# Scoring every head twice, once for the row maxima and once transposed, in both attentions of a four-stage block

### Which function is being tuned?

```python
# x: (16, 512, 256) float32; 16 heads of 16; ffn: 256 -> 704 -> 256 on FP4-rounded operands
x = x + attn_a(layernorm(x))   # own layernorm, RoPE, causal mask; adds its input
x = x + ffn(layernorm(x))
x = x + attn_b(layernorm(x))   # no mask; scores get pos_bias[head, i - j + 511]
x = x + ffn(layernorm(x))
# each attention: softmax(q k^T / 4 [+ bias]) v, then an output projection
```

### What does the change do?

Both attentions are rewritten around chunks of four heads, 128 keys and all queries; a batch element has 16 chunks, and each step handles one. First, 12 steps ahead, TensorE scores 128 queries of the four heads against the keys, and VectorE only takes the row maximum (in b with the bias added in the same pass; in a the mask is added by a small matmul). The maxima are transposed, split into three bf16 parts and moved through DRAM onto three more rows of the q stack, against rows of -1 in the k stack. A second matmul then writes the scores already transposed, maximum subtracted, and no float32 transpose or subtraction of scores is left. In b the bias must be in PSUM before this second matmul adds to it: ScalarE copies it there for three heads of four (`seed`), and four transposing matmuls of bias tiles put it there for the fourth. One exponential covers two heads. The weighing takes one matmul of all queries for each head. ScalarE's two bf16 conversions of each projected item go to GpSimd, the pair swap's DMA issue goes from ScalarE to the sync engine, b's bias table is loaded in one transfer that VectorE and ScalarE wait for, and the hardware loop over batch elements is unrolled. The feed-forward functions are unchanged.

The core of it (replaced functions stand above):

```diff
+TROWS = KROWS + 3
+STACKS = 3
+RES = 4
+PERIOD = (H // G) * NT
+CHUNKS = B * PERIOD
+LEAD = 12
+FIRST_STEP = -36
...
+ACT_SEEDS = (2, 1)
...
+MISC_USES = ((0, 0, "item", 1, 2), (1, 0, "o", -1, 3), (1, 1, "item", 1, 3), (2, 0, "heads", -1, 0),
+             (3, 0, "v", 1, 0), (4, 0, "top", 0, 1), (4, 1, "v", 1, 1), (5, 0, "o", 0, 0), (5, 1, "z", 2, 0),
+             (6, 0, "z", 2, 1), (7, 0, "item", 2, 0), (8, 0, "item", 2, 1), (9, 0, "o", 0, 1),
+             (10, 0, "heads", -1, 1), (11, 0, "out", -1, 0), (12, 0, "top", 1, 0), (13, 0, "o", 0, 2),
+             (14, 0, "out", -1, 1))
...
+        q_stack = [sb(f"q_stack{i}", [TROWS, HT, L], BF16) for i in range(STACKS)]
+        k_stack = [sb(f"k_stack{i}", [TROWS, HT, L], BF16) for i in range(STACKS)]
+        biased = None if rotary else sb("biased", [P, L])
+        probs = sb("probs", [P, 2, G, L])
+        s_ps = [ps(f"s_ps{i}", [P, L]) for i in range(2)]
+        t_ps = [ps(f"t_ps{i}", [P, 2, L]) for i in range(2)]
...
+            def move_tops(n):
+                sp.wait_ge(top_split, n + 1)
+                since(sp, top_loaded[n % 2], 16 * (n // 2))
+                sp.dma_start(tops[n % 2], top_t[:, :, :]).then_inc(top_saved[n % 2], 16)
+                since(sp, turned, 16 * (n - STACKS + 1))
+                sp.wait_ge(top_saved[n % 2], 16 * (n // 2 + 1))
+                sp.dma_start(q_stack[n % STACKS][KROWS:TROWS, :, :].rearrange("a h (t n) -> a (h t) n", n=P),
+                             tops[n % 2].rearrange("r a n -> a r n")).then_inc(top_loaded[n % 2], 16)
...
+            def row_max(s, i):
+                (n, gi, qt), u = chunk(s), unit_of(s, i)
+                heads, keys = packed(qt), keys_of(qt)
+                h = G * gi + i + 1 - heads
+                row = top[:, n % 2, 0:HT * NT].rearrange("p (h t) -> p h t", t=NT)
+                dve.wait_ge(scored, u + 1)
+                if s % 8 == 0 and i == heads - 1:
+                    since(dve, misc_filled, upto("top", (n - 2) // 2, n % 2))
+                if rotary:
+                    dve.tensor_reduce(out=row[:, h:h + heads, qt],
+                                      in_=s_ps[u % 2][:, 0:heads * keys].rearrange("p (h k) -> p h k", h=heads),
+                                      op=ALU.max, axis=AX.X).then_inc(maxed, 1)
+                else:
+                    since(dve, maxed, u)
+                    dve.tensor_tensor_reduce(out=biased[:, :], in0=s_ps[u % 2][:, :],
+                                             in1=table[:, n % 2 * HT + h, P * qt:P * qt + L],
+                                             scale=1.0, scalar=-3.0e38, op0=ALU.add, op1=ALU.max,
+                                             accum_out=row[:, h, qt:qt + 1]).then_inc(maxed, 1)
...
+            def split_tops(n):
+                rows = HT * NT
+                dve.wait_ge(misc_filled, upto("top", n // 2, n % 2))
+                if n:
+                    dve.wait_ge(top_saved[(n - 1) % 2], 16 * ((n - 1) // 2 + 1))
+                dve.tensor_copy(top_t[:, 0, :], misc[0:rows, 0:P]).then_inc(top_hi, 1)
+                dve.wait_ge(top_hi, n + 1)
+                dve.tensor_tensor(top_rest[:, :], misc[0:rows, 0:P], top_t[:, 0, :], ALU.subtract).then_inc(misc_read, 1)
+                dve.wait_ge(misc_read, upto("top", n // 2, n % 2))
+                dve.tensor_copy(top_t[:, 1, :], top_rest[:, :]).then_inc(top_mid, 1)
+                dve.wait_ge(top_mid, n + 1)
+                dve.tensor_tensor(top_t[:, 2, :], top_rest[:, :], top_t[:, 1, :], ALU.subtract).then_inc(top_split, 1)
...
+            def seed(s, pr):
+                n, gi, kt = chunk(s)
+                h = n % 2 * HT + G * gi + 2 * pr
+                act.wait_ge(primed, 1)
+                since(act, probs_ready, 2 * s + pr - 1)
+                hs = ACT_SEEDS[pr]
+                act.activation(t_ps[pr][:, 0:hs, :], table[:, h:h + hs, P * kt:P * kt + L], ACT.Copy)\
+                    .then_inc(seeded, 1)
+            def exps(s, pr):
+                q0 = first_q(chunk(s)[2])
+                act.wait_ge(turned, 2 * s + pr + 1)
+                since(act, weighed, s - 1)
+                act.activation(probs[:, s % 2, 2 * pr:2 * pr + 2, q0:L], t_ps[pr][:, :, q0:L], ACT.Exp,
...
+            for step in range(FIRST_STEP, LAST_STEP):
+                b, r = divmod(step, PERIOD)
+                for pr in range(2):
+                    if 0 <= step < CHUNKS:
+                        exps(step, pr)
+                    if pr == 0:
+                        early(b, r)
+                for pr in range(2):
+                    if not rotary and 0 <= step + 1 < CHUNKS:
+                        seed(step + 1, pr)
+                    if pr == 0:
+                        late(b, r)
...
+            def score(s, i):
+                (n, gi, qt), u = chunk(s), unit_of(s, i)
+                h, keys = G * gi + i, keys_of(qt)
+                place = i % packed(qt)
+                if s % 8 == 0 and i == 0:
+                    pe.wait_ge(stack_loaded[n % STACKS], LOADS * (n // STACKS + 1))
+                if place == 0:
+                    since(pe, maxed, u - 1)
+                ins = pe.matmul(s_ps[u % 2][:, place * keys:(place + 1) * keys],
+                                q_stack[n % STACKS][0:KROWS, h, qt * P:(qt + 1) * P],
+                                k_stack[n % STACKS][0:KROWS, h, 0:keys],
+                                start=(place == 0), stop=not rotary, skip_group_check=True)
+                if rotary:
+                    ins = pe.matmul(s_ps[u % 2][:, (place + 1) * keys - P:(place + 1) * keys], ident_b[:, :], mask[:, :],
+                                    start=False, stop=True, skip_group_check=True)
+                if ends_unit(s, i):
+            def turn(s, pr):
+                n, gi, kt = chunk(s)
+                q0 = first_q(kt)
+                if s % 8 == 0 and pr == 0:
+                    pe.wait_ge(stack_loaded[n % STACKS], LOADS * (n // STACKS + 1))
+                    pe.wait_ge(top_loaded[n % 2], 16 * (n // 2 + 1))
+                since(pe, probs_ready, 2 * s + pr - 1)
+                if not rotary:
+                    pe.wait_ge(seeded, 2 * s + pr + 1)
+                for i in range(2):
+                    h = G * gi + 2 * pr + i
+                    if not rotary and i >= ACT_SEEDS[pr]:
+                        for t in range(NT):
+                            pe.matmul(t_ps[pr][:, i, t * P:(t + 1) * P],
+                                      table[:, n % 2 * HT + h, P * (kt + t):P * (kt + t + 1)], ident[:, :],
+                                      is_transpose=True, start=(t == 0), stop=False, skip_group_check=True)
+                    ins = pe.matmul(t_ps[pr][:, i, q0:L], k_stack[n % STACKS][0:TROWS, h, kt * P:(kt + 1) * P],
+                                    q_stack[n % STACKS][0:TROWS, h, q0:L], start=rotary, stop=not rotary,
+                                    skip_group_check=True)
+                    if rotary:
+                        ins = pe.matmul(t_ps[pr][:, i, q0:q0 + P], ident_b[:, :], mask_t[:, :],
+                                        start=False, stop=True, skip_group_check=True)
+                ins.then_inc(turned, 1)
+            def weigh(s):
+                n, gi, kt = chunk(s)
+                b, g, q0 = s // PERIOD, s % PERIOD // NT, first_q(kt)
+                pe.wait_ge(probs_ready, 2 * s + 2)
+                if s % PERIOD == 0:
+                    pe.wait_ge(misc_read, upto("v", b, 1))
+                if kt == 0:
+                    since(pe, o_copied, s // NT)
+                for j in range(G):
+                    ins = pe.matmul(o_ps[VW * j:VW * (j + 1), q0:L], values[:, b % 2, kt, G * g + j, :],
+                                    probs[:, s % 2, j, q0:L], start=(kt == 0), stop=(kt == NT - 1),
+                                    tile_position=(0, VW * j), skip_group_check=True)
+                ins.then_inc(weighed, 1)
...
+            for step in range(FIRST_STEP, LAST_STEP):
+                b, r = divmod(step, PERIOD)
+                for i in range(G):
+                    if scoring(step):
+                        score(step + LEAD, i)
+                    if i == 0 and 0 <= step < CHUNKS:
+                        turn(step, 0)
+                    if i == 1:
+                        if 0 <= step - 1 < CHUNKS:
+                            weigh(step - 1)
+                        fill_misc(step, 0)
+                    if i == 2 and 0 <= step < CHUNKS:
+                        turn(step, 1)
+                    if i == 3:
+                        fill_misc(step, 1)
...
```

More of the change, by code:

```diff
@@ L234, in attention @@
+        rest = sb("rest", [P, L])
         parts = sb("parts", [P, 2, NPART, L], BF16)
[L235 to L257, removed]
@@ L286, in attention @@
+        weights = WeightStages(sb, sem, *ffn_weights, ident, [t[:, i, :] for t in t_ps for i in range(2)],
```

(253 more changed lines are left out.)

665 lines of the change are left out of this document (194 added, 471 removed).

### What did one profiled run look like?

The page is one execution under the profiler, slowest core; times in us unless marked ns, Lnnn a source line. Parts: engine busy times, 40 slices in busy tenths (PEclk is TensorE's granted clock), DMA queues, the critical chain, the costliest instruction groups (busy, mean ns, idle before and its releaser), DMA issues. The chain is left out here.

```text
span 4223.8 us, 98618 instructions
## 1 busy us (share of the span) xinstructions
PE 3696.7 (88%) x29218; PEld 2455.8 (58%) x29218; DVE 3511.9 (83%) x9546; ACT 2112.2 (50%) x4487; POOL 1236.1 (29%) x1017
## 2 busy tenths in 40 slices
PE   4888888888887888888599999999999997888888
PEld 2555555555554666666366666666666664666666
DVE  7888888888886998998488788888878886999997
ACT  3556656665663222222366666666666663222222
POOL 3333333333331444444211111111111111444443
PEclk8999999999998999999799999999999998999999
DMA  3453353353450111111533332333333220111111
GB/s 96 82 105 81 78 104 78 80 105 75 81 104 21 37 37 37 37 37 37 143 65 70 73 68 57 62 57 68 73 70 66 57 56 22 38 37 37 37 37 35
DMA packets 268210, 268.62 MB, mean 64 GB/s; under 512 B 23760, under 2 KB 257104, under 8 KB 267856
## 3 DMA queue, kind: packets, MB, share of 16 engines
q1 hardware_dynamic: 257616, 247.62, 27.7%
q10 hardware_dynamic: 10240, 16.79, 1.6%
HBM read 163.65 MB, written 83.89 MB: 59 GB/s over the span
## 5 line engine op out<-in xcount | busy, mean ns | idle before, releaser
L597 DVE CUSTOM_DVE_ANT_0 b_biased<-b_s_ps,b_table 128x512 f32<-128x512 f32 x1024 | 692.1, 684 | 195.7 <-PE b_s_ps L851 185.4
L745 ACT ACTIVATE b_probs<-b_t_ps 128x512 f32<-128x512 f32 x1024 | 610.4, 596 | 426.0 <-PE b_t_ps L861 426.0
L861 PE MATMUL b_t_ps<-b_flip,b_shifted 128*128 128x128 f32 x4096 | 634.9, 278 | 0.7 <-DVE b_shifted L608 0.4
L861 PEld LDWEIGHTS b_t_ps<-b_flip,b_shifted 128*128 128x128 f32 x4096 | 527.0, 144 | 117.8 <-DVE b_shifted L608 13.9
L597 DVE CUSTOM_DVE_ANT_0 a_biased<-a_s_ps,a_table 128x128 f32<-128x128 f32 (+3 forms) x1024 | 487.3, 485 | 106.7 <-PE a_s_ps L851 46.5
L745 ACT ACTIVATE a_probs<-a_t_ps 128x128 f32<-128x128 f32 (+3 forms) x1024 | 441.7, 436 | 259.0 <-PE a_t_ps L861 237.9
L861 PE MATMUL a_t_ps<-ident,a_shifted 128*128 128x128 f32 x2560 | 470.9, 283 | 101.1 <-DVE a_shifted L608 95.5
L851 PE MATMUL b_s_ps<-b_k_stack,b_q_stack 96*128 96x512 bf16 x1024 | 404.2, 396 | 76.8 <-issue 52.2
L608 DVE TENSOR_SCALAR b_shifted<-b_biased,b_top 128x512 f32<-128x512 f32 x768 | 429.1, 559 | 3.0 <-PE b_t_ps L861 3.0
L861 PEld LDWEIGHTS a_t_ps<-ident,a_shifted 128*128 128x128 f32 x2560 | 297.4, 142 | 224.1 <-DVE a_shifted L608 121.1
L1349 PE MATMUL f_down<-wd_t,f_h_t 128*128 128x256 f32 x1536 | 421.6, 433 | 5.0 <-DVE f_x_out L1224 3.4
(11 more groups left out here) (161 smaller groups left out, 6222.6 us busy)
## 6 DMA issues: line engine op xcount, KB each, us to landing
qk_parts<-a_parts SPq DMA_DIRECT2D x64, 384.0 KB, 2.7
a_q_stack<-qk_parts SPq DMA_DIRECT2D x192, 128.0 KB, 4.6
a_k_stack<-qk_parts SPq DMA_DIRECT2D x192, 128.0 KB, 4.4
qk_parts<-b_parts SPq DMA_DIRECT2D x64, 384.0 KB, 2.5
b_q_stack<-qk_parts SPq DMA_DIRECT2D x192, 128.0 KB, 4.3
b_k_stack<-qk_parts SPq DMA_DIRECT2D x192, 128.0 KB, 4.6
a_swapped<-a_plain ACTq DMA_DIRECT2D x128, 128.0 KB, 2.1
a_x_in<-in_x SPq DMA_DIRECT2D x16, 512.0 KB, 5.1
```

Of the source, the lines that this page charges most:

```text
L597: dve.tensor_tensor_reduce(out=biased[:, n % RING, 0:keys], in0=s_ps[n % RING][:, 0:keys], in1=table[:, 0 if rotary else head, first:first ...
L745: act.activation(probs[:, u % 2, m % G, 0:keys // P, :], t_ps[m % 2][:, 0:keys].rearrange("p (k q) -> p k q", q=P), ACT.Exp, scale=-1.0 if ...
L861: ins = pe.transpose(t_ps[m % 2][:, k * P:(k + 1) * P], shifted[:, m % RING, k * P:(k + 1) * P], (ident if rotary else flip)[:, :])
```

### How long did it take before?

| What | Value |
|---|---|
| Median time | 4226.48 us |
| Span of the profiled execution | 4223.8 us |
| TensorE (PE) busy | 3696.7 us (88%) |
| VectorE (DVE) busy | 3511.9 us (83%) |
| ScalarE (ACT) busy | 2112.2 us (50%) |
| GpSimd (POOL) busy | 1236.1 us (29%) |
| Attention a, seen in the instructions by stretch | about 0 to 1295 us |
| Attention b | about 2005 to 3525 us |

### Faster or slower?

New time over old: 1.0777, so slower.

The changed kernel takes 4559.94 us (median of 4 runs, 4547.64 to 4563.25): 1.0777 of before, 95% interval 1.0762 to 1.0791. The kernel before took 4227.90 us in four runs beside it, so the changed one is 332 us slower.

What follows compares the result with a forecast made beforehand. The prediction took both attentions to be bound by TensorE, closely followed by VectorE, with b then held by a chain through two in-order engines. Net -240 us in a and -5 in b gave 3985 us, likely between 3860 and 4120.

Steps and rivals of the forecast that it cites:

- b's chain is near 5.5 us a step: Attention b: matmuls, scores, weighing, projection, exponential and seed follow each other through two in-order engines, near 5.5 us a step.
- 16 matmuls of 47 ns: Attention b: weighing's busy work before the change, expected to take about 0.55 us in the changed kernel's chain.
- Projection work, put at 0.6 us: Attention b: projection work as one member of the chain through two in-order engines, 0.6 us.
- ScalarE's terms: Attention b: ScalarE has about 4.2 us a step: two exponentials about 2.05, seeds 1.65, the rest 0.5.
- The 278 ns: Attention b: price of an exponential of 128 columns, growing to 596 ns at 512.
- That saves 0.2 to 0.3 us a step: Attention b: a step near 5.5 us instead of 5.76 saves 0.2 to 0.3 us, 60 us in all.
- A step of a falls from 4.94 to 3.6 us, 240 us net: Attention a: the shorter step saves 340 us over 256 steps, a serial start gives back about 100; net -240.
- 3.3 us of PE's work: Attention a: TensorE's need per four-head step: scorings with mask matmuls 2.1, weighing 0.4, projections and rest 0.8 us.
- some 0.3 us of stalls: Attention a: some stalls on top of TensorE's 3.3 us make a step of 3.6 us.
- a later start: Attention a: a serial start (first preparation, weights, 12 steps of maxima only) gives back about 100 us.
- The later start takes most of b's gain: Attention b: the later start takes most of the 60 us saved in the steps, leaving net -5.
- The strongest way to slower: b's chain 6.3 us, waiting on VectorE's maxima; a held at 4.8 by GpSimd's splits and stack loads; about 4330 us.

### Why was the prediction wrong?

The prediction was 3985 us with 3860 to 4120 as its range and a 0.91 chance of faster; the kernel takes 4560 us, 1.0777 of before. Attention a was to gain 240 us and lost 21; attention b was to gain 5 and lost some 315. A step below is one chunk of four heads, 128 keys and all queries; an attention has 256.

**The main cause of the loss.** In attention b the bias copy for a step's first pair of heads stands behind the second exponential of the step before in ScalarE's queue, though it needs only the first exponential. PE waits for it, and its own queue holds weighing and projection work between the two pairs. With that one copy moved ahead of the exponential, and nothing else changed, the kernel took 4141.2 us: 419 us less than the changed kernel's 4559.9, and 2.0% less than before. A step of b went from 6.61 to 5.00 us; before the change it took 5.66 us for the same amount of scores. So the loss of 332 us is an order of two instructions, not the double scoring nor the copies, which the faster kernel has too.

**"b's chain is near 5.5 us a step."** The prediction summed the loop through PE's queue and ScalarE's queue; it named the right members and priced them 1.1 us too low. The mis-sized terms are the float32 matmuls. The prediction counted one record of the trace for each call in the program, but a float32 matmul that is not a transpose has two (a float32 transpose has one: 720 records for four calls in each of 180 steps). In the trace of the kernel before, weighing in b has 5552 records for 694 head-steps, 8 each, for 4 calls in the program. So "16 matmuls of 47 ns" were 32, 1.5 us, and the 0.55 us predicted for weighing measured 1.29 us (232.6 us busy over 180 steps of the changed b), or 1.06 us in the round of the timeline. Projection work, put at 0.6 us, adds up in the same stretch to 1.56 us (280.4 us over 180 steps, all of it, a part lying elsewhere in the step). These busy times are upper figures, because those of different groups overlap: PE's groups add up to 1133 us where PE is busy 925. The Trainium skill says in "FP8 and Floating Point Precision", section "TensorE Precision Notes", that true float32 takes 4 passes through the array. The trace agrees in time: two bf16 matmuls of 512 columns take 0.59 us and one 0.38, so one more costs 0.21 us, while two float32 calls of the same length, four records, take 1.98 us, so one more costs about 0.9 (half of 1.98, less the latency).

ScalarE's terms were right: the two exponentials and two copies of a step were put at 2.05 and 1.65 us, and one exponential measured 1.025 us, the copies 1.02 and 0.60. The 278 ns from which the exponential was priced belongs to a copy of outputs (128 by 128), not to an exponential; the price held all the same.

**"That saves 0.2 to 0.3 us a step."** The prediction read a serial loop of 5.5 us as a price, and did not ask whether it had to be one. All of PE's work in a step is 5.14 us busy, ScalarE's 3.84 (692.0 us over 180 steps); a step of 6.61 is far above either. The second exponential and the copy, 1.03 and 1.02 us, are in the loop by their order alone. The Trainium skill states in "TensorE: Matmul & The Clock Gate", section "Architectural detail: the array is 16× 32×32, not 1× 128×128", that the queues of ScalarE and VectorE are strictly first in, first out. The run with the copy moved up agrees, since the same instructions in another order made 419 us.

**"A step of a falls from 4.94 to 3.6 us, 240 us net."** The sum was 3.3 us of PE's work and some 0.3 us of stalls. In the stretch from which the 4.94 was read, 300 to 1100 us, a step of the changed kernel took 4.89 us: 3.94 us of PE busy (643.7 us over 163.5 steps) and 0.96 us of PE idle, of which 0.67 us ended with VectorE's maxima (109.5 us). So PE's work was put 0.6 us too low and its waits about as much. In PE's work the float32 terms are again too small: weighing measured 0.78 us (127.4 us over these steps, put at 0.4), projection and the rest 1.53 us (250 us, put at 0.8), both upper figures as in b. Counted over all of a, from first to last transposed scores, a step fell from 4.88 to 4.64 us; so a saved 61 us in its steps, lost 81 us by a later start (the prediction put that at about 100), and ended 21 us longer. With maxima over 32 keys only the kernel took 53 us less, with the pair swap's transfers issued by ScalarE 29 us less, with bf16 weighing in a 67 us less. The first two left most of the wait that they were aimed at (PE's for maxima 97 us of 110, VectorE's for transfers 50 of 65), so what splits a's loss among PE's volume and its waits was not settled.

**"The later start takes most of b's gain."** Right in kind: b's first transposed scores come 112 us after the stage begins, against 45 us before. But that cost stood beside a loss of 244 us in the steps, where a gain was forecast.

**The strongest way to slower,** with b's step at 6.3 us and a's at 4.8, 4330 us in all, was given 0.07. Its mechanism is near to what happened in b, with waits at PE for ScalarE's copy in place of waits for VectorE's maxima, and its price was still too low.

### What carries over to other kernels?

When two in-order engines hand a buffer to and fro, write the round down as a loop and ask of each member whether data or only its place in a queue puts it there; an instruction that needs an early result belongs right behind that result. Count a matmul's records against its calls in the program before a price by record is used. A loop that leaves its engines idle isn't cured by taking work out of it: with weighing in bf16, 0.85 us less by its busy time, a step of b fell by 0.38 us; with one copy reordered it fell by 1.61.

### What was not expected of the hardware?

- The granted clock of PE took part in the price of the waits. In b it was 0.92 with PE busy 77% of the stretch, 0.90 and 0.87 in the two runs that took work from PE and left its wait (the bias transposes in one, the float32 weighing in the other), and 1.00, the 2.4 GHz level, in the run without the wait (PE busy 91%). The same b matmuls cost 5.14 us busy a step at 0.92 and 4.64 us at 1.00, some 0.5 of the 1.6 us that the order was worth; by the clocks alone (5.14 times 0.92 is 4.73) it would be 0.4, an estimate.
- Four float32 weighing matmuls of 512 columns on four column groups took 1.06 us in the timeline (8 records), where four float32 projection records of the same length, one after another, took 1.98 us: about a quarter of the time for each record.
